# Another order of the engines' instruction lists in the front stage of a gated cross-attention program

## What was changed

Calls are moved within the lists of the four engines; no call is added, dropped or altered, and no wait is changed except in its place. The core of the diff, list by list (GpSimd, VectorE, ScalarE, TensorE):

```diff
             G.affine_select(out=k['ident'][:], ...)
-            ln.on_pool(pool, 0)
             G.memset(k['ones'][:], 1.0).then_inc(q['consts_made'], 1)
             G.memset(k['magic'][:], MAGIC).then_inc(q['consts_made'], 1)
             G.memset(probs[:], 0.0).then_inc(q['consts_made'], 1)
             G.memset(k['unmagic'][:], -MAGIC).then_inc(q['consts_made'], 1)
+            ln.on_pool(pool, 0)
             weights.centre(pool, 0)
...
             weigh(1, 0)
-            weights.centre(pool, 5)
+            weigh(1, 1)
             rms(0)
-            weigh(1, 1)
+            centre_context(1)
             weigh(1, 2)
             weigh(1, 3)
             rms(1)
-            centre_context(1)
+            weights.centre(pool, 5)
```

```diff
             ln.moments(dve, 0)
+            ln.apply(dve, 0, lambda j: an[:, 0, j, :])
             weights.mean(dve, 0)
-            ln.apply(dve, 0, lambda j: an[:, 0, j, :])
             weights.mean(dve, 1)
             dve.wait_ge(x_loaded[1], 16)
             ln.moments(dve, 1)
             ln.apply(dve, 1, lambda j: an[:, 1, j, :])
+            weights.mean(dve, 2)
             dve.wait_ge(q['v_loaded'], 48)
             less_max(0)
-            weights.mean(dve, 2)
             keep_values(0)
             divide(0)
+            dve.wait_ge(q['gate_made'], 1)
+            weights.scale(dve)
             add_attention(0)
             ln.moments(dve, 2)
-            dve.wait_ge(q['gate_made'], 1)
-            weights.scale(dve)
+            context_mean(0)
             ln.apply(dve, 2, lambda j: xn[:, 0, j, :])
             weights.mean(dve, 3)
             largest(0)
             tern.means(dve)
-            context_mean(0)
             token_scales(0)
             less_max(1)
+            round_tokens(0)
+            divide(1)
+            keep_values(1)
             tern.clip(dve, 0)
-            round_tokens(0)
-            keep_values(1)
-            divide(1)
             add_attention(1)
+            product_scales(0)
             tern.clip(dve, 1)
-            product_scales(0)
...
             hidden_scales(0)
+            round_hidden(0, 0)
+            round_hidden(0, 1)
             weights.low(dve, 3)
-            round_hidden(0, 0)
             weights.low(dve, 4)
-            round_hidden(0, 1)
             hidden(1, 7)
```

```diff
             keep_qk(1, 0)
+            weights.high(act, 0)
             keep_qk(1, 1)
             tern.scale(act, 0)
             exponent(1)
-            weights.high(act, 0)
-            weights.high(act, 1)
             keep_probs(1)
             tern.scale(act, 1)
-            keep_integers(0)
             tern.scale(act, 2)
             keep_context(0)
             keep_context(1)
+            keep_integers(0)
+            keep_context(2)
             gated(0, 0)
-            keep_context(2)
             gated(0, 1)
+            weights.high(act, 1)
...
             weights.high(act, 4)
-            weights.high(act, 5)
+            keep_hidden(0, 0)
             square(1, 2)
-            keep_hidden(0, 0)
```

```diff
             context(1)
+            context(2)
             gate_up(0, 0)
-            context(2)
+            gate_up(0, 1)
             context(3)
-            gate_up(0, 1)
...
             context(14)
+            turn_hidden(0, 0)
             context(15)
-            turn_hidden(0, 0)
             turn_hidden(0, 1)
...
             down(1, 0)
+            down(1, 1)
             turn_hidden(1, 2)
             context(21)
-            down(1, 1)
             turn_hidden(1, 3)
```

More of the change, by code:

```diff
@@ L960, in _ @@
             token_scales(1)
+            product_scales(1)
             round_tokens(1)
             hidden(0, 2)
-            product_scales(1)
             hidden(0, 3)
             weights.mean(dve, 4)
+            weights.low(dve, 1)
             hidden(0, 4)
-            weights.low(dve, 1)
             hidden(0, 5)
-            context_mean(1)
+            weights.mean(dve, 5)
+            hidden_largest(0, 0)
             hidden(0, 6)
-            hidden_largest(0, 0)
             hidden(0, 7)
@@ L974, in _ @@
             hidden(1, 0)
+            hidden(1, 1)
             hidden_largest(0, 1)
-            hidden(1, 1)
+            hidden_largest(0, 2)
+            hidden(1, 2)
             mean_square(0)
-            hidden(1, 2)
-            weights.mean(dve, 5)
             hidden(1, 3)
-            hidden_largest(0, 2)
+            context_mean(1)
+            hidden_largest(0, 3)
+            dve.wait_ge(q['ln_loaded'], 96)
+            V.reciprocal(inv[:], ins[:]).then_inc(q['ins_done'], 1)
             hidden(1, 4)
-            hidden_largest(0, 3)
             weights.low(dve, 2)
@@ L987, in _ @@
             hidden_scales(0)
+            round_hidden(0, 0)
+            round_hidden(0, 1)
             weights.low(dve, 3)
-            round_hidden(0, 0)
             weights.low(dve, 4)
-            round_hidden(0, 1)
             hidden(1, 7)
-            dve.wait_ge(q['ln_loaded'], 96)
-            V.reciprocal(inv[:], ins[:]).then_inc(q['ins_done'], 1)
             hidden_largest(1, 0)
@@ L1128, in _ @@
             gated(0, 3)
-            weights.high(act, 2)
             keep_context(4)
+            keep_integers(1)
+            keep_context(5)
             gated(0, 4)
+            square(0, 1)
             gated(0, 5)
-            keep_context(5)
-            square(0, 1)
-            gated(0, 6)
             keep_context(6)
             square(0, 2)
-            keep_integers(1)
+            gated(0, 6)
             gated(0, 7)
             keep_context(7)
+            square(0, 3)
             gated(1, 0)
-            square(0, 3)
+            gated(1, 1)
+            weights.high(act, 2)
             keep_context(8)
-            keep_context(9)
-            gated(1, 1)
             gated(1, 2)
             square(1, 0)
+            keep_context(9)
             gated(1, 3)
             keep_context(10)
+            square(1, 1)
             gated(1, 4)
-            square(1, 1)
+            weights.high(act, 3)
+            gated(1, 5)
             keep_context(11)
-            gated(1, 5)
+            gated(1, 6)
             keep_context(12)
-            gated(1, 6)
-            weights.high(act, 3)
+            keep_context(13)
             gated(1, 7)
-            keep_context(13)
             weights.high(act, 4)
-            weights.high(act, 5)
+            keep_hidden(0, 0)
             square(1, 2)
-            keep_hidden(0, 0)
             keep_context(14)
@@ L1167, in _ @@
             keep_context(EARLY)
-            keep_context(17)
-            weights.high(act, 6)
-            keep_context(18)
             keep_hidden(0, 2)
             keep_hidden(0, 3)
-            weights.high(act, 7)
+            keep_context(17)
+            weights.high(act, 5)
+            keep_context(18)
             keep_hidden(1, 0)
             keep_context(19)
-            keep_context(20)
+            weights.high(act, 6)
             keep_hidden(1, 1)
@@ L1180, in _ @@
             over_scale(1)
+            keep_hidden(1, 2)
+            weights.high(act, 7)
+            keep_hidden(1, 3)
+            keep_context(20)
             over_scale(2)
-            keep_hidden(1, 2)
-            keep_hidden(1, 3)
+            over_scale(3)
             keep_context(21)
-            over_scale(3)
+            keep_context(22)
             over_scale(4)
+            keep_context(23)
             over_scale(5)
-            keep_context(22)
             over_scale(6)
-            keep_context(23)
             over_scale(7)
@@ L1361, in _ @@
             context(5)
+            turn_integers(1)
             gate_up(0, 4)
-            turn_integers(1)
             gate_up(0, 5)
             context(6)
+            context(7)
             gate_up(0, 6)
-            context(7)
             gate_up(0, 7)
@@ L1370, in _ @@
             gate_up(1, 0)
+            gate_up(1, 1)
             context(9)
-            gate_up(1, 1)
             gate_up(1, 2)
+            gate_up(1, 3)
             context(10)
-            gate_up(1, 3)
+            gate_up(1, 4)
             context(11)
-            gate_up(1, 4)
             gate_up(1, 5)
```

## The computation

```python
x = x + tanh(g_xattn[0]) * attention0(layernorm(x))       # 8 tiles of 128 tokens
x = x + tanh(g_ffn[0]) * ffn0(layernorm(x))               # silu(gate) * up, RMS norm, down
# ffn0: tokens rounded to 8 bits, weights rounded to {-1, 0, 1} times their mean magnitude
# layer 1 then needs: layernorm(x) scaled and rounded to fp8; its q and k weights centred
# per head and split in a high and a low part; the context's k and v projections (ctx @ w_kv_x)
x = x + tanh(g_xattn[1]) * grouped_attention(layernorm(x), ctx)
x = x + tanh(g_ffn[1]) * experts(layernorm(x))            # 7 routed experts and a shared one
```

## Baseline

| what | value |
| --- | --- |
| profiled execution's own time | 595.5 us |
| its span | 593.8 us |
| PE busy | 554.6 us (93%) |
| DVE busy | 469.5 us (79%) |
| ACT busy | 379.6 us (64%) |
| POOL busy | 366.6 us (62%) |
| first PE work of the stage after the front | at 134.74 us |
| DVE busy in 60 to 75, 75 to 90, 90 to 105 us | 13.96, 14.79, 13.84 us |
| PE busy in the same stretches | 15.00, 14.45, 12.74 us |

### One profiled run, no edit

One profiled execution on the slowest core, in us unless ns is written; L12 is line 12 of the kernel. 1 busy time (PEld: TensorE's weight loads), 2 busy tenths in 40 slices (PEclk: granted clock), 3 DMA queues, 4 the chain that ended last, 5 costly groups with the idle time before them and its releaser, 6 DMA issues.

```text
span 593.8 us, 11742 instructions
## 1 busy us (share of the span) xinstructions
PE 554.6 (93%) x4250; PEld 442.7 (75%) x4250; DVE 469.5 (79%) x972; ACT 379.6 (64%) x797; POOL 366.6 (62%) x299
## 2 busy tenths in 40 slices
PE   1998998969979999999989999999999999999996
PEld 0555444735658888888878788888888888888885
DVE  5399999787889999999999899999997754433433
ACT  1468778767876877777777877778764245343231
POOL 4031384204679878888789878787777527755231
PEclk9999999998989999999999999999999999999999
DMA  7793222115542041131482322223301001310002
GB/s 215 254 324 137 89 89 88 72 54 162 176 134 65 2 143 36 30 115 36 170 293 91 121 76 56 72 76 87 90 19 54 2 1 53 107 37 1 1 1 71
DMA packets 44569, 54.94 MB, mean 93 GB/s; under 512 B 8416, under 2 KB 30816, under 8 KB 44512
## 3 DMA queue, kind: packets, MB, share of 16 engines
q1 hardware_dynamic: 44512, 54.20, 27.9%
HBM read 41.60 MB, written 12.58 MB: 91 GB/s over the span
## 4 chain that ended last, share of the span: by engine, by line
PE 66%; DVE 4%; POOL 2%; issue 2%; ACT 1%; DVEq 0%; POOLq 0%
PE g_proj L2257 14%; PE g_proj L2345 10%; PE g_turn L2287 6%; PE g_op L2326 5%; PE g_scores L2300 5%; PE g_op L2265 3%; PE g_op L474 2%; PE g_op L475 2%; PE g_op L476 2%; PE g_proj L459 2%; PE g_proj L461 2%; PE g_proj L460 2%; PE g_turn L2309 2%; PE g_turn L459 1%; PE g_scores L459 1%
## 5 line engine op out<-in xcount | busy, mean ns | idle before, releaser
L1635 POOL TENSOR_TENSOR g_rs<-g_ve,neg_half 128x4 f32<-128x4 f32 x80 | 86.6, 1092 | 33.5 <-ACT g_ve L2007 32.6
L1656 POOL TENSOR_TENSOR g_cat<-g_yb,g_kb 128x1024 fp32r<-128x1024 bf16 x32 | 70.9, 2224 | 24.7 <-DVE g_yb L1819 24.7
L2257 PE MATMUL g_proj<-w_hi,g_xqc 128*128 128x512 f32 x192 | 84.8, 441 | 0.1
L503 POOL TENSOR_TENSOR m_h_lo<-m_h,m_h_hi 128x512 fp32r<-128x512 f32 x32 | 41.5, 1295 | 57.8 <-ACT m_h_hi L490 57.8
L2257 PE MATMUL g_proj<-w_lo,g_xqc 128*128 128x512 f32 x192 | 76.2, 397 | 0.0
L2033 ACT ACTIVATE g_qn<-g_proj,g_rs 128x128 f32<-128x128 f32 x192 | 54.9, 372 | 22.7 <-POOL g_rs L1635 12.6
L1763 DVE BATCH_NORM_STATS2 g_stats<-g_proj 128x6 f32<-128x256 f32 x160 | 60.3, 419 | 8.9 <-PE g_proj L2257 7.7
L2287 PE MATMUL g_turn<-ident,g_qn 128*128 128x128 f32 x384 | 57.4, 278 | 6.1 <-ACT g_qn L2033 6.1
L2287 PEld LDWEIGHTS g_turn<-ident,g_qn 128*128 128x128 f32 x384 | 44.2, 141 | 13.1 <-ACT g_qn L2033 6.7
L490 ACT ACTIVATE m_h_hi<-m_h 128x512 fp32r<-128x512 f32 x32 | 20.3, 633 | 49.2 <-DVE m_h L497 49.2
L1323 PE MATMUL f_bank<-f_w_ctx,f_ctxT 128*128 128x512 f32 x96 | 44.1, 592 | 0.0
(11 more groups left out here) (242 smaller groups left out, 1638.5 us busy)
## 6 DMA issues: line engine op xcount, KB each, us to landing
kvx_rows<-f_kept SPq DMA_DIRECT2D x24, 256.0 KB, 2.4
g_ksq<-kvx_rows SPq DMA_DIRECT2D x8, 512.0 KB, 4.6
g_kraw<-kvx_rows SPq DMA_DIRECT2D x16, 256.0 KB, 3.2
g_v<-kvx_rows SPq DMA_DIRECT2D x8, 512.0 KB, 4.1
m_raw<-in_L_W SPq DMA_DIRECT2D x16, 256.0 KB, 3.3
c_raw<-in_L_wqT SPq DMA_DIRECT2D x4, 512.0 KB, 5.7
f_w_ctx<-in_L_wkvxT SPq DMA_DIRECT2D x4, 512.0 KB, 7.3
c_praw<-in_L_wprojT SPq DMA_DIRECT2D x4, 512.0 KB, 5.5
```

What stands on the lines that cost most here:

```text
L1635: G.tensor_tensor(rs[:, at % NORMS, :], ve[:, at % NORMS, :], k["half"][:, 0:4], ALU.pow).then_inc(q["rs_done"], 1)
L1656: G.tensor_tensor(cat[:, h].rearrange("p h (b s) -> p b h s", b=2), yb[:, h, :].rearrange("p (b h s) -> p b h s", b=2, s=SEQ), kb[:, h, :] ...
L2257: last = T.matmul(bank(n, i)[:], xqc[:, n % 2, view * KT + c_, :], w[:, c_, :], start=c_ == 0 and part == 0, stop=c_ == KT - 1 and part == 1)
```

## Timing with the edit

The kernel needs nearly the same time, 0.37% less.

The changed kernel took 593.81 us, the median of 20 executions, against 596.76 us (20 executions) for the kernel before. The medians differ by 2.95 us. The estimated ratio is 0.9963 with a 95% interval of 0.9946 to 0.998: 0.37% faster, about 2.2 us.

A forecast was written before the change was run, and what follows sets the result against it. TensorE bounds the front stage's middle, VectorE almost as full; engine-to-engine chains set its start and end. Terms 0.6 + 0.9 + 0.4 = 1.9 us, less 0.2 for new waits: 1.7 off 596.2 gives 594.5 us, range 591.8 to 597.0.

The forecast's parts named there:

- The first normalisation saves 2.5 us, and all but 0.6 us is lost to the arrival of x.: Start of front stage: normalisation without GpSimd centring beside it saves 2.5 us; x's second half at 19.81 us leaves 0.6.
- VectorE's idle time ahead of the first scores takes a mean of 1.2 us, worth 0.9 us.: Before the first scores: the 1.21 us mean standing behind them fills VectorE's 2.92 us gap, counted as 0.9 us.
- The moved means and the earlier values and rounded tokens bring TensorE to the mixed part about 1.5 us ahead.: Early front stage: context mean and scaling move to waits, values and rounded tokens come earlier; TensorE about 1.5 us ahead.
- The later moves change little, as TensorE and VectorE stay full.: Later in the front stage: moves change little because TensorE and VectorE stay full; no gain in the sum.
- The stated danger: Moved means and late ScalarE rounding meet GpSimd's weighing or delay gate products: about 599.5 us; slower by over 0.5%: 0.07.
- The wait of 1.11 us at the hidden turns is covered, 0.4 us of it gets through.: At 98.20 us: context product covers TensorE's wait for ScalarE; VectorE's unchanged total work lets some 0.4 us through.
- The chain of the tail stays, counted as 0, and the rest of the program only starts earlier.: Front stage's end: chain from last down product over normalisation and turn stays, 0 us; the rest should only start earlier.

The follow-up runs named there:

- the early part alone: Kernel before with only the change's orders up to the first gate and up product, in all four lists; 597.37 us, ratio 1.0025.
- middle and tail alone: Changed kernel with all four lists up to the first gate and up product put back as before; 592.95 us, ratio 0.9959.
- the tail alone: Kernel before with earlier hidden rounding, ScalarE's copy ahead of a square, a context product between hidden turns, and the orders behind; 596.58 us, ratio 1.0006.
- the middle with GpSimd's old list: Kernel before with the change's VectorE, ScalarE and TensorE order from first to last gate pair, GpSimd's list as before; 597.06 us, ratio 1.0011.

## Afterwards

### Why the prediction was right in its number and wrong in its way

The prediction was 594.5 us within 591.8 to 597.0 us, most likely within 0.5% of the kernel before. Measured were 593.81 us and a ratio of 0.9963 (0.9946 to 0.998). The size and the direction hold; the way there does not, so the size came out right by luck.

**The main cause of the measured gain** lies in the middle and the tail of the front stage, where TensorE lost three waits: 0.56 and 1.15 us for steps of VectorE that had been held up beside GpSimd, and 1.11 us for ScalarE at the second turn of the hidden rows. From the third pair of gate and up products to the start of the next stage the kernel before took 72.58 us, the changed one 69.25 us, 3.33 us less: 2.05 us up to the last gate and up product (27.54 instead of 29.59 us) and 1.27 us from there to the second turn of the hidden rows (5.18 instead of 6.45 us). The early part of the change works against it: in the profiled executions it made TensorE reach that third pair 1.52 us late (63.68 instead of 62.16 us). 3.33 less 1.52 is the 1.81 us by which the next stage begins earlier. The runs show both: with the early part put back as before, the rest of the change alone took 592.95 us (ratio 0.9959, 0.9939 to 0.9979) and again 69.25 us for that stretch; the early part alone took 597.37 us (ratio 1.0025, 1.0004 to 1.0047).

Point by point:

- *The first normalisation saves 2.5 us, and all but 0.6 us is lost to the arrival of x.* Right in the mechanism. It took 1.39 instead of 3.83 us once GpSimd was idle beside it, and TensorE then waited 0.47 us for the second group's normalised rows, where it had not waited before. Its turn of the second group ended 1.04 us earlier, but x itself came 0.70 us earlier in that execution, so 0.34 us is left of the 0.6 us.
- *VectorE's idle time ahead of the first scores takes a mean of 1.2 us, worth 0.9 us.* The mean did go into idle time, which fell from 2.92 to 1.06 us, but the term was too large: from its first scores to the first product of probabilities and values TensorE took 6.53 instead of 6.76 us, 0.2 us less. VectorE's gap was not TensorE's.
- *The moved means and the earlier values and rounded tokens bring TensorE to the mixed part about 1.5 us ahead.* This is the step that failed. The context mean was counted as work moved to a wait, and its own wait was not looked at: the load of its weights ended at about 39.0 us, VectorE stood 3.22 us for it, and the normalisation behind it began at 40.34 instead of 37.98 us. TensorE then idled 2.44 us, and the granted clock was 0.57 from 48 to 52 us. The lead of 1.3 us (0.70 us of it from x) became a lag of 1.5 us. With the context mean alone put back behind the ternary means, the changed kernel took 590.96 us (ratio to before 0.9914, 0.9892 to 0.9937) against 593.81 us: one call in the wrong place costs about 2.9 us. Without moving that one call the rest of the early part is a gain: 590.96 us against the 592.95 us of middle and tail alone, 2.0 us by the medians. The profiles show less of it, 1.97 us at the third gate pair, of which x's earlier arrival (18.54 instead of 19.81 us) is 1.27 us, so its size stays between 0.7 and 2.0 us. The whole change without that call gained 5.2 us by the medians, against 2.95 us with it.
- *The later moves change little, as TensorE and VectorE stay full.* Wrong. VectorE was full partly of waiting: a scaling of 8 columns took 2.33 us and a low part 2.99 us beside a multiplication of GpSimd, where the changed kernel has 0.17 and 1.74 us. The two waits of TensorE behind them, 0.56 and 1.15 us, were gone, and the last gate pair went from 1.52 us behind to 0.53 us ahead, 2.05 us. With the new order of the other three engines in the middle, but GpSimd's old list, a scaling and a low part still took 1.31 and 2.69 us, two waits of 0.48 and 0.53 us stayed, and only 0.9 us came of the 2.05 us. The stated danger, that moved steps meet GpSimd, is real, but here it worked the other way round. When the mean with the 2.33 us scaling was moved up alone, its scaling still took 1.35 us beside another multiplication, a scaling of 4 columns took 1.74 instead of 0.21 us, the low part 3.28 instead of 2.99 us, and the kernel took 599.17 us (ratio 1.0039, 1.0023 to 1.0056).
- *The wait of 1.11 us at the hidden turns is covered, 0.4 us of it gets through.* Right in the mechanism, the term was too small: the lead grew from 0.53 to 1.80 us there, 1.27 us. With the moves of the tail alone the stretch from the third pair to the next stage was 1.01 us shorter in the profile, but the time was no lower (596.58 us, ratio 1.0006, 0.9991 to 1.0022): nine of twelve executions had a lower mean clock.
- *The chain of the tail stays, counted as 0, and the rest of the program only starts earlier.* Right in the profiles: the lead was 1.80 us at the second hidden turn and 1.81 us at the next stage, and the span behind it was 459.17 against 459.06 us.

The sum was thus right by two errors against each other: the 1.5 us hoped of the start turned to 1.5 us lost (3 us off), and the middle and the hidden turns brought 3.3 us where 0.4 us was counted.

Why small steps are held: the Trainium skill ("SBUF — State Buffer", "Who interferes with whom") says that VectorE and GpSimd share a port pair as an exclusive lock for the whole instruction, taken by `tensor_scalar` in its fast modes and by two inputs in SBUF, never by `tensor_reduce`. The traces agree: the scaling of 2.33 us ended at 84.55 us and GpSimd's multiplication at 84.52 us, while reductions kept 1.21 us and hidden steps, with one input in PSUM, kept 0.74 us.

Open: the middle with GpSimd's old list and the tail, each alone, shorten the stretch by 0.95 and 1.01 us, and together with GpSimd's new list by 3.33 us. Of the 1.37 us between, 1.11 us lies ahead of the last gate pair, where GpSimd's list is what differs. That it is the centring of the sixth chunk, now behind the weighing, is likely and was not run alone. Why some orders run more often at a lower mean clock is open as well.

### What to carry to other kernels

Before work is moved into a gap, ask what that work itself waits for: an instruction list stops at its first unmet wait, and a load that would have been done a few places later can cost more than the gap was worth (here 2.9 us). A busy engine is not yet a full one: look for instructions far longer than their like, and for what GpSimd does beside them. Move VectorE's and GpSimd's steps together and read the timeline again, since here the next step in line inherited the collision.

### What the runs showed that was not expected

- TensorE idle for 2.44 us was followed by a granted clock of 0.57 over 4 us; in the kernel with the early part alone, stretches of 4 us at 0.74, 0.50 and 0.90 went with an idle time of 2.40 us and a second one of 1.26 us, and the lag at the third pair was 4.33 instead of 1.52 us. The same kind of wait can so have quite different prices.
- A lead or lag at the third gate pair passed unchanged to the next stage, 70 us later: that stretch took 69.23 to 69.25 us in three kernels that reached it at 60.19, 62.61 and 63.68 us. In the changed kernel TensorE was busy all the time from 60 to 105 us of it.
- The mean clock of an execution takes a few levels, and the time follows: in the kernel with the tail alone 594.4 to 594.7 us at 0.991, 596.5 to 597.2 us at 0.985 to 0.987, and 598.5 to 598.7 us at 0.981. Changes of one or two us can hide behind how often an order falls into the lower ones.
